# The low part of the projection weights, subtracted on VectorE instead of GpSimd

**Profiler page.** How to read it: one execution, slowest core, us unless ns; L and a number is a source line. 1 busy time by engine, 2 the same in 40 slices (tenths; PEclk the granted TensorE clock), 3 DMA queues, 4 the chain that set the end, 5 groups by cost and what they waited for, 6 DMA issues and landing times.

```text
span 2115.6 us, 27393 instructions
## 1 busy us (share of the span) xinstructions
PE 1768.7 (84%) x9352; PEld 1400.0 (66%) x9352; DVE 1642.1 (78%) x1867; ACT 1107.5 (52%) x1476; POOL 681.4 (32%) x424
## 2 busy tenths in 40 slices
PE   0001899898989898987778999999999999988998
PEld 0001677676767676765656777777777777776887
DVE  7998778989898989898966767676776767647664
ACT  3341566666666666653535665656566655634110
POOL 0000344444344444442304443434434444410000
PEclk9999999999999999998979999999999999999999
DMA  2000222222222222221222332223222232222000
GB/s 89 0 0 35 85 86 76 75 76 74 79 71 80 70 80 70 80 90 45 70 75 81 110 101 82 83 80 99 84 70 87 70 108 80 90 61 85 15 10 15
DMA packets 59580, 148.79 MB, mean 70 GB/s; under 512 B 10464, under 2 KB 10720, under 8 KB 59152
## 3 DMA queue, kind: packets, MB, share of 16 engines
q1 hardware_dynamic: 58960, 146.12, 21.6%
q0 software_dynamic: 576, 2.10, 0.3%
HBM read 129.30 MB, written 2.10 MB: 62 GB/s over the span
## 4 chain that ended last, share of the span: by engine, by line
PE 47%; DVE 28%; issue 14%; POOL 5%; ACT 4%; DVEq 0%; DMA 0%; ACTq 0%; SPq 0%; POOLq 0%
DVE zsel L1042 7%; PE ps_O L476 4%; PE ps_O L477 4%; PE ps_O L478 4%; PE ps_X L476 4%; DVE xc L1152 4%; PE ps_X L478 4%; PE ps_X L477 4%; DVE dsel L1042 4%; PE ps_G L476 3%; PE ps_G L478 3%; PE ps_G L477 3%; PE ps_Y L560 3%; DVE wol L1177 3%; POOL wl_ L428 2%
## 5 line engine op out<-in xcount | busy, mean ns | idle before, releaser
L428 POOL TENSOR_TENSOR wl_<-wraw,wh 128x1024 fp32r<-128x1024 f32 x128 | 322.0, 2516 | 181.6 <-ACT wh L804 181.6
L440 POOL TENSOR_TENSOR gacc<-gacc,gsq 128x512 f32<-128x512 f32 x112 | 165.4, 1477 | 654.3 <-ACT gsq L918 654.3
L1152 DVE SCALAR_TENSOR_TENSOR xc<-ps_X,wo,xc 128x496 f32<-128x496 f32 (+2 forms) x384 | 275.2, 717 | 70.3 <-ACT xc L878 60.9
L915 ACT ACTIVATE gh<-gg 128x512 fp32r<-128x512 f32 x128 | 80.6, 630 | 338.6 <-DVE gg L1172 338.6
L476 PE MATMUL ps_O<-woh,gh 128*128 128x512 f32 x512 | 217.6, 425 | 45.3 <-DVE acc L1195 23.0
L476 PE MATMUL ps_X<-xh,wh 128*128 128x512 f32 x512 | 216.8, 423 | 30.0 <-POOL wl_ L428 20.4
L1177 DVE SCALAR_TENSOR_TENSOR wol<-wo,woh 128x512 fp32r<-128x512 f32 x128 | 222.5, 1738 | 0.9 <-ACT woh L848 0.9
L476 PE MATMUL ps_X<-xh,wbh 128*128 128x512 f32 x64 | 28.7, 448 | 224.6 <-DVE xl L1016 216.8
L476 PE MATMUL ps_G<-xh,wh 128*128 128x512 f32 x512 | 212.8, 416 | 1.1 <-DVE v L1188 0.9
L477 PE MATMUL ps_O<-wol,gh 128*128 128x512 f32 x512 | 208.8, 408 | 0.0
L478 PE MATMUL ps_O<-woh,gl 128*128 128x512 f32 x512 | 208.4, 407 | 0.0
(11 more groups left out here) (290 smaller groups left out, 4255.2 us busy)
## 6 DMA issues: line engine op xcount, KB each, us to landing
wraw<-in_w_raw SPq DMA_DIRECT2D x130, 512.0 KB, 3.4
wo<-in_w_out SPq DMA_DIRECT2D x130, 259.5 KB, 3.5
bd<-sco SPq DMA_DIRECT2D x256, 64.0 KB, 2.0
wbc<-in_w_bc SPq DMA_DIRECT2D x17, 517.0 KB, 5.0
acc<-in_x_cols SPq DMA_DIRECT2D x4, 1024.0 KB, 6.5
stage<-in_w SPq DMA_DIRECT2D x4, 896.0 KB, 5.0
stage<-in_w2t SPq DMA_DIRECT2D x4, 896.0 KB, 4.8
acc<-in_x_rows SPq DMA_DIRECT2D x2, 1024.0 KB, 8.6
```

Source lines behind the costliest of these rows:

```text
L428: nc.gpsimd.tensor_tensor(wl_[:, b1, :], wraw[:, b1, :], wh[:, b1, :].bitcast(F32), ALU.subtract).then_inc(wl_done, 1)
L440: nc.gpsimd.tensor_tensor(gacc[:, :], gacc[:, :], src, ALU.add).then_inc(gacc_done, 1)
L915: nc.scalar.activation(gh[:, b1, :], gg[:, b1, :], ACT.Copy).then_inc(gh_done, 1)
L1152: ins = nc.vector.scalar_tensor_tensor(out=d[:, :, k:], in0=src[:, :, :L - k], scalar=w[:, CK - 1 - k:CK - k], in1=d[:, :, k:], op0=ALU.mu ...
```

**Starting point.**

| | before |
|---|---|
| device time, median of 3 runs | 2110.48 us |
| profiled execution, span | 2115.6 us |
| TensorE products busy | 1768.7 us (84%) |
| VectorE busy | 1642.1 us (78%) |
| ScalarE busy | 1107.5 us (52%) |
| GpSimd busy | 681.4 us (32%) |
| from 115 to 600 us (first half): TensorE, VectorE busy | 361.9, 408.9 of 485 us |
| from 600 to 1000 us (first half): TensorE, VectorE busy | 352.0, 352.2 of 400 us |
| from 1050 to 1500 us (second half): TensorE, VectorE busy | 425.6, 320.1 of 450 us |
| from 1500 to 1760 us (second half): TensorE, VectorE busy | 256.9, 184.3 of 260 us |

**Computes.**

```python
proj = input_states @ in_proj_w.T
gate, xBC, dt = ...
xBC = silu(conv(xBC) + conv_b)              # depthwise, 4 taps, over time
y = ssd(x, A, B, C, D, dt, dt_bias)         # 128 heads of 64, chunks of 32
g = y * silu(gate)
g = gg * rsqrt(mean(gg * gg, over a group) + EPS) * norm_w
out = g @ out_w.T
```

**Change tried.** The subtraction that makes wl_ for the next slot is taken out of GpSimd's loop and put into VectorE's, right behind the subtraction that makes wol. It has the same operands and the same buffers. `low_part` is a helper that issues one VectorE subtraction.

```diff
--- before.py
+++ after.py
@@ -421,12 +421,6 @@
                     n = g * SLOTS + s
                     if half < 2 and (s == 0 or (s % 2 and s < SLOTS - 1)):
                         output_sums(s and s + 1)
-                    if half < 2:
-
-                        b1 = (s + 1) % 2
-                        pool.wait_ge(wh_done, n + 2)
-                        nc.gpsimd.tensor_tensor(wl_[:, b1, :], wraw[:, b1, :], wh[:, b1, :].bitcast(F32),
-                                                ALU.subtract).then_inc(wl_done, 1)
                     if s == 0 and is_at(g, 0):
                         continue
                     pool.wait_ge(gsq_done, n)
@@ -1253,6 +1247,9 @@
                         group_columns()
                     if not (first and s == 0):
                         out_weights_low(s, n)
+                    dve.wait_ge(wh_done, n + 2)
+                    wait(dve, g_proj, n)
+                    low_part(wl_[:, 1 - b0, :], wraw[:, 1 - b0, :], wh[:, 1 - b0, :]).then_inc(wl_done, 1)
                     if s == SLOTS - 1:
                         dve.wait_ge(wbh_done, g + 2)
                         low_part(wbl[:, :], wbc[:, 0:2 * HID], wbh[:, :]).then_inc(wbl_done, 1)
```

**Effect.** Change in run time: -0.95%.

The changed kernel takes 2090.32 us (median of 4 runs), the kernel before 2110.32 us beside it: a ratio of 0.9905, 95% interval 0.9886 to 0.9924. It is faster by 20 us, 0.95% (0.8% to 1.1% by the interval). One of the four runs of the kernel before took 4553.48 us; the other three lie between 2110.16 and 2110.48 us, and it moves the median by under 0.2 us.

What follows compares the result with a forecast made beforehand. The prediction took VectorE as nearly the limit in the first half and TensorE as the limit in the second. From 2110 us, -15 us for TensorE's waits and 0 for VectorE's balance gave 2095 us, range 2065 to 2128 us.

Steps and rivals of the forecast that it cites:

- The price on VectorE: VectorE pays for the wl_ subtraction itself: about 128 x 1.21 = 155 us of added work.
- What comes back in the second half: VectorE's wol subtraction falls from 1.91 to 0.75 us, saving 1.17 us a slot against 1.21 us paid.
- What comes back in the first half: On VectorE, wol saves 0.62 us and the zsel copies 0.26 us a slot, together 0.88 us.
- 0.33 us a slot that were to be missing at worst: VectorE's first-half shortfall, near 20 us over 64 slots, less what gl and the small copies regain.
- VectorE's balance taken as 0 in time: VectorE's added subtraction and the time it regains were counted together as 0 us of the kernel's time.
- strongest case to the other side: VectorE limits the whole first half, only wol is regained: 38 us more, with new TensorE waits about 2150 us.
- TensorE's waits for wl_, counted as -15 us of 20.4 us: TensorE's 20.4 us of waits for GpSimd's result before the first product should mostly go: -15 us.
- The sum of 2095 us: Whole kernel: 2110 us less 15 us for TensorE's waits, with 0 for VectorE's balance, gives 2095 us.

**Why the prediction was right.**

The measured gain of 20 us has two causes of about the same size, one in each half. In a group of eight slots, the low part of slot 4's projection weights is subtracted in slot 3.

In the second half TensorE is the limit, and it gets this low part 1.09 us sooner. Before, GpSimd was still in two products for the decay sums (m1) when the weights were ready, began 0.72 us late and took 2.82 us, and TensorE sat idle for 1.04 us. This is 1.1 us in each of 8 groups, some 9 us. With this one subtraction of each group moved, the groups of the second half took 92.5 us, against 93.6 us before and 92.4 us with all eight moved; with the seven others moved and this one kept on GpSimd they took 93.5 us.

In the first half VectorE is nearly the limit, and a hold on it ends. In slots 1 and 3 a copy of two numbers per partition took 2.36 us, as it ended only with GpSimd's subtraction. VectorE now makes the subtraction in 1.21 us and the copy in 0.15 us, and the Y sum, the next step that others wait for, starts 1.06 us sooner in slot 1 of the seventh group and 1.06 us in slot 3 of the sixth. The groups took 1.7 us less, some 10 us over six of them. With slot 4's subtraction alone moved (which ends the hold in slot 3) they took 1.0 us less, with the seven others (which end it in slot 1) 0.7 us less. That the copy is what was held is read from the traces; no run moved the copy by itself. In time, the first of these kernels took 2097.43 us, 14.1 us of the gain from both halves, and the second 2105.86 us, 5.2 us of it.

That VectorE can take over 157 us of work at no cost is what makes either possible, and it rests on the end of the hold between the two engines: with a useless subtraction kept on GpSimd beside the changed kernel the time was 2180.41 us, 90 us more than the changed kernel. With GpSimd filling a buffer in its place the time was 2090.84 us, so it is not the load on GpSimd that counted.

**The price on VectorE**, 128 x 1.21 = 155 us from an instruction of the same shape: measured 156.6 us, 1.22 us each. Right.

**What comes back in the second half**, the output-weight subtraction wol from 1.91 to 0.75 us, 1.17 us a slot: measured 1.91 to 0.79 us, 1.12 us. Right. The 0.75 us was read from the Y sum, one of whose inputs lies in PSUM, so it was not quite the same kind; a wol that is not held takes 0.74 us.

**What comes back in the first half**, wol from 1.37 to 0.75 us and 0.26 us from the predicated copies into zsel: wol fell only to 0.93 us, 0.44 us instead of 0.62 us, as it is still held in slots 1, 3 and 5, where it starts beside GpSimd's m1 products (1.19 to 1.27 us there after the change). The zsel copies fell from 3.26 to 2.59 us, 0.67 of the 0.77 us, or 0.23 us a slot. The tiny copies into cell, which the prediction only mentioned, gave more: from 300 to 800 us they fell from 25.7 to 3.7 us, 0.58 us a slot. The 0.33 us a slot that were to be missing at worst did not go missing.

**VectorE's balance taken as 0 in time**: as a sum of work this was right, 156.6 us paid and 154.8 us regained. In time it was the step that missed. A balance of 0 over VectorE says nothing of where in the group it is free sooner, and the relief in slots 1 and 3 of the first half was worth some 10 us. TensorE's wait for the emptied output banks, which stands behind the Y sum of slot 1, fell from 23.0 to 16.6 us over that half. How near VectorE is to the limit there shows with the subtraction left out (16 of 1,024 columns kept): the groups of the first half fell from 103.3 to 97.2 us and those of the second stayed at 92.4 us. The prediction's strongest case to the other side, with 0.62 us regained against 1.21 us paid, did not come, because the cell and zsel copies paid the rest.

**TensorE's waits for wl_, counted as -15 us of 20.4 us**: they fell to 7.9 us, 12.5 us less. The 9.4 us of the second half bought time. In the first half the waits stand mostly at slot 6 and fell from 9.8 to 6.8 us, which bought little or nothing: in the sixth group slots 4 to 6 took 22.3 us with the full change, and 22.3 us as well with slot 4's subtraction alone moved, where slot 6's is still made on GpSimd. So the term was some 6 us too large. Its reason was told too generally: in most slots wl_ was in time on either engine.

**The sum of 2095 us** was 5 us too high, and it came this near partly by luck: 6 us too much for TensorE's waits and 10 to 11 us too little for VectorE's relief.

On the hold the Trainium skill has a rule, in "SBUF — State Buffer", section "Who interferes with whom": a VectorE instruction with two SBUF inputs contends with a GpSimd instruction that reads SBUF, not with one that only writes it, and an instruction with at most one SBUF input outside the two-port modes does not contend. This case agrees in its parts. VectorE's subtractions with two inputs in SBUF went from 1.66 us beside a subtracting GpSimd to 0.84 us beside a filling one, and the taps, which take one input from PSUM, had a mean of 717 ns in both of these runs, as before and after the change. The same section of the Trainium skill names copies among the operations that can enter a two-port mode, says that VectorE in such a mode contends with GpSimd, and that the second to issue is blocked until the first has finished. The trace agrees: the cell copies of 0.15 us took 2.36 us behind a subtraction and 0.65 us behind a filling, and ended within 0.03 us of GpSimd's instruction in both. That they ran in such a mode is not shown by a trace.

On the two engines' speed the Trainium skill, in "GPSIMD Engine Reference", section "3.1 Elementwise — side-by-side cycle accounting", gives GpSimd's elementwise add of two tensors of 2,048 columns 1.96 times VectorE's time. Here, for 1,024 columns, the mean was 2.52 us against 1.22 us, 2.06 times. Without the 35 subtractions of GpSimd that began beside a wol it was 2.39 us, 1.96 times, so the trace agrees.

**What to carry to other kernels.**

When two engines hold each other up, count an operation on the side engine at what it takes from the main one too: here 157 us of work moved over and VectorE's busy time stayed the same, because the same amount of holding went away. Then look slot by slot, as an even balance says nothing of the end: for the few places where the consumer waited for the result, and for those where the hold stood ahead of something on the path. One subtraction in eight was worth 14 of the 20 us, as it stood in a place of each kind. A prediction whose terms miss in opposite directions can still hit the time, so check the terms. Before an operation is moved ahead in an in-order queue, see what it waits for, since all behind it will wait as well (30 us here).

**What the runs showed of the hardware that was not expected.**

A VectorE copy of two elements per partition took 2.36 us when it came 0.5 us into a GpSimd subtraction, in 12 places of the kernel before, and ended with it. Such copies also took 0.65 us in 12 places where they came 1.07 us into GpSimd's filling of a buffer (1.69 us); VectorE's subtractions wol took 0.84 us on average in that run, as with no filling.

The hold works both ways: in the kernel before, GpSimd's subtraction took 2.79 to 2.87 us in the 35 places where it began while VectorE was in wol, and 2.34 to 2.47 us in the 93 others.

The hold moved to the instruction that came first: with GpSimd subtracting beside VectorE's own subtraction, wol (1.66 us on average) and wl_ (1.79 us) took it, and the cell copies behind them were at 0.16 us.
